# Staging and splitting the weights of a group-norm attention block: four buffers, query and key columns first, and the first normalising on three engines

**Profiler page.** The page is one execution under the profiler, slowest core; times in us unless marked ns, Lnnn a source line. Parts: engine busy times, 40 slices in busy tenths (PEclk is TensorE's granted clock), DMA queues, the critical chain, the costliest instruction groups (busy, mean ns, idle before and its releaser), DMA issues.

```text
span 3438.9 us, 93392 instructions
## 1 busy us (share of the span) xinstructions
PE 3328.4 (97%) x37040; PEld 1780.8 (52%) x37040; DVE 2631.3 (77%) x2277; ACT 2452.9 (71%) x2761; POOL 1525.2 (44%) x1019
## 2 busy tenths in 40 slices
PE   5999999999999999999999999999999999999998
PEld 2455555555555555555555455555555555555554
DVE  6878778777787777877777687876878778787775
ACT  2777777767777677776777777776777767777776
POOL 2443636345353453634436254353533626345442
PEclk9999999999999999999999999999999999999999
DMA  2222232232322423313223132222223231241231
GB/s 92 66 54 72 78 84 60 57 90 64 84 66 48 109 47 82 82 35 106 63 72 81 48 90 61 75 78 69 73 60 81 69 87 58 57 103 51 60 79 47
DMA packets 249869, 243.71 MB, mean 71 GB/s; under 512 B 159296, under 2 KB 159296, under 8 KB 249408
## 3 DMA queue, kind: packets, MB, share of 16 engines
q1 hardware_dynamic: 249408, 237.36, 27.3%
HBM read 69.22 MB, written 33.55 MB: 30 GB/s over the span
## 4 chain that ended last, share of the span: by engine, by line
PE 93%; issue 2%; ACT 2%; DVE 2%; POOL 0%; DMA 0%; SPq 0%; DVEq 0%; ACTq 0%; POOLq 0%
PE sc L892 12%; PE sc L893 12%; PE proj L800 12%; PE proj L802 12%; PE proj L801 12%; PE o_acc L908 8%; PE side L871 8%; PE o_acc L916 7%; PE o_acc L910 7%; ACT ph L527 1%; ACT p L520 1%; PE sc L800 1%; PE sc L801 1%; PE sc L802 1%; ACT vh L504 1%
## 5 line engine op out<-in xcount | busy, mean ns | idle before, releaser
L520 ACT ACTIVATE p<-sc 128x1024 f32<-128x1024 f32 x1024 | 1049.1, 1024 | 843.1 <-PE sc L893 832.2
L381 POOL TENSOR_TENSOR pl<-p,ph 128x1024 f16<-128x1024 f32 x252 | 539.1, 2139 | 1607.1 <-ACT ph L527 1603.9
L654 DVE TENSOR_REDUCE max_all<-side 128x2 f32<-128x2048 f32 x512 | 1169.5, 2284 | 67.1 <-PE side L871 66.9
L527 ACT ACTIVATE ph<-p 128x1024 f16<-128x1024 f32 x1024 | 1082.4, 1057 | 33.2
L671 DVE TENSOR_TENSOR pl<-p,ph 128x1024 f16<-128x1024 f32 x772 | 1025.8, 1329 | 22.8 <-ACT ph L527 22.8
L892 PE MATMUL sc<-q_cross,k_cross 128*128 128x512 f16 x2048 | 778.6, 380 | 30.6 <-issue 14.6
L893 PE MATMUL sc<-q_main,k_main 65*128 65x512 f16 x2048 | 780.7, 381 | 0.0
L908 PEld LDWEIGHTS o_acc<-vh,ph 128*128 128x128 f16 x8192 | 544.6, 98 | 278.1 <-issue 213.0
L908 PE MATMUL o_acc<-vh,ph 128*128 128x65 f16 x8192 | 635.9, 194 | 0.5 <-ACT ph L527 0.5
L910 PE MATMUL o_acc<-vl,ph 128*128 128x64 f16 x8192 | 630.8, 194 | 1.8 <-issue 1.8
L910 PEld LDWEIGHTS o_acc<-vl,ph 128*128 128x128 f16 x8192 | 533.1, 98 | 65.0 <-issue 2.6
(11 more groups left out here) (107 smaller groups left out, 3387.2 us busy)
## 6 DMA issues: line engine op xcount, KB each, us to landing
x_sb<-x SPq DMA_DIRECT2D x64, 512.0 KB, 6.6
stage<-x SPq DMA_DIRECT2D x120, 256.0 KB, 4.3
y<-stage SPq DMA_DIRECT2D x120, 256.0 KB, 2.0
q_cross<-nat_h SPq DMA_DIRECT2D x128, 128.0 KB, 2.3
q_cross<-nat_l SPq DMA_DIRECT2D x128, 128.0 KB, 2.3
k_cross<-nat_l SPq DMA_DIRECT2D x128, 128.0 KB, 2.6
k_cross<-nat_h SPq DMA_DIRECT2D x128, 128.0 KB, 2.7
q_main<-nat_h SPq DMA_DIRECT2D x128, 128.0 KB, 2.7
```

Of the source, the lines that this page charges most:

```text
L520: nc.scalar.activation(p32[:, s % 2, :, :], sc[:, :, :], ACT.Exp, scale=1.0 / MS).then_inc(exp_done, 1)
L527: nc.scalar.activation(ph[:, s % RING, :, :], p32[:, s % 2, :, :], ACT.Copy).then_inc(ph_done, 1)
L654: nc.vector.tensor_reduce(max_all[:, :, n], side[:, :, :, :].rearrange("p h k t -> p h (k t)"), axis=AX.X, op=ALU.max).then_inc(max_reduce ...
```

**Old kernel.**

| | before |
|---|---|
| median of three runs | 3440.42 us (3439.87 to 3443.06) |
| the profiled execution | 3440.79 us, span 3438.9 us |
| granted TensorE clock, mean | 0.996 |
| busy: TensorE, VectorE | 3328.4 us (97%), 2631.3 us (77%) |
| busy: ScalarE, GpSimd | 2452.9 us (71%), 1525.2 us (44%) |
| chain that ended last | TensorE 93%, issue 2%, ScalarE 2%, VectorE 2% |

**Reference program.**

```python
def group_norm(x, gamma, beta):
    xg = x.reshape(B, GROUPS, C // GROUPS, T)
    mean = xg.mean(axis=(2, 3), keepdims=True)
    var = xg.var(axis=(2, 3), keepdims=True)
    xn = (xg - mean) * jax.lax.rsqrt(var + EPS)
    return xn.reshape(B, C, T) * gamma[None, :, None] + beta[None, :, None]

def qkv_attention(qkv, num_heads):          # 8 heads of 64 channels
    q, k, v = jnp.split(qkv, 3, axis=1)
    ...                                     # q and k scaled by 64 ** -0.25
    w = jnp.einsum('bct,bcs->bts', q, k)
    w = jax.nn.softmax(w.astype(jnp.float32), axis=-1)
    return jnp.einsum('bts,bcs->bct', w, v).reshape(B, -1, T)

xn = group_norm(x.reshape(16, 512, 1024), gamma, beta)    # 32 groups, float32
qkv = jnp.einsum('oc,bct->bot', w_qkv, xn) + b_qkv[None, :, None]
h = qkv_attention(qkv, 8)
out = xn + jnp.einsum('oc,bct->bot', w_proj, h) + b_proj[None, :, None]
```

**Modification.** Raw weights are staged in four buffers (`p32`, `stage`, `ph`, `pl`), so no load waits for a split. All query and key columns are loaded ahead of the value columns and the output weights, and are split first. The first batch's channel tiles are normalised by GpSimd (0, 2), ScalarE (1) and VectorE (3), and the low parts are made by GpSimd (1, 3) and VectorE (0, 2). Three of the four small operations that form scale and shift go to VectorE. Semaphores for the normalised tiles are one for each tile. The output weights are split between the steps k = 0 to 4, and the sum of the value bias runs behind k = 5.

```diff
         def raw_w(c):
-            flat = (stage[:, :, :].rearrange("p a t -> p (a t)") if c % 2 else
-                    p32[:, :, :, :].rearrange("p s h t -> p (s h t)"))
-            return flat[:, 0:3 * C], flat[:, 3 * C:4 * C]
+            flat = (p32[:, :, :, :].rearrange("p s h t -> p (s h t)"), stage[:, :, :].rearrange("p a t -> p (a t)"),
+                    ph[:, :, :, :].rearrange("p s h t -> p (s h t)").bitcast(f32),
+                    pl[:, :, :, :].rearrange("p s h t -> p (s h t)").bitcast(f32))[c]
+            return flat[:, 0:2 * C], flat[:, 2 * C:3 * C], flat[:, 3 * C:4 * C]
...
             for c in range(CT):
                 sp.dma_start(x_sb[:, c, :], x_v[0, :, c, :]).then_inc(x_loaded[c], 16)
             for c in range(CT):
-                if c >= 2:
-                    sp.wait_ge(w_split_l, 2 * (c - 1))
-                sp.dma_start(raw_w(c)[0], wqkv_v[:, c, :]).then_inc(w_loaded[c % 2], 16)
-                sp.dma_start(raw_w(c)[1], wproj_v[:, c, :]).then_inc(w_loaded[c % 2], 16)
-            sp.wait_ge(w_split_l, 2 * CT)
+                sp.dma_start(raw_w(c)[0], wqkv_v[:, c, 0:2 * C]).then_inc(wqk_loaded[c], 16)
+            for c in range(CT):
+                sp.dma_start(raw_w(c)[1], wqkv_v[:, c, 2 * C:3 * C]).then_inc(wvp_loaded[c], 16)
+                sp.dma_start(raw_w(c)[2], wproj_v[:, c, :]).then_inc(wvp_loaded[c], 16)
+            sp.wait_ge(wv_lo, CT)
+            sp.wait_ge(wp_lo, CT)
             for j in range(CT):
                 sp.sem_inc(stage_free[j], 16)
...
-            affine_form(0)
-            for c in range(CT):
-                normalise(c)
-            for c in range(CT):
-                low_normalised(0, c)
+            pool.wait_ge(var_eps_done, 1)
+            nc.gpsimd.tensor_tensor(rstd[:, :], var_eps[:, :], minus_half[:, :], ALU.pow).then_inc(affine, 1)
+            pool.wait_ge(affine, 4)
+            normalise(0)
+            normalise(2)
+            low_normalised(0, 1)
+            low_normalised(0, 3)
             pool.wait_ge(bproj_ready, 1)
...
+            def wqk_high(c):
+                act.wait_ge(wqk_loaded[c], 16)
+                nc.scalar.activation(wq_h[:, c, 0:2 * C], raw_w(c)[0], ACT.Copy, scale=WS).then_inc(wqk_hi, 1)
+
+            def wv_high(c):
+                act.wait_ge(wvp_loaded[c], 32)
+                nc.scalar.activation(wq_h[:, c, 2 * C:3 * C], raw_w(c)[1], ACT.Copy, scale=WS).then_inc(wv_hi, 1)
+
+            def wp_high(c):
+                nc.scalar.activation(wp_h[:, c, :], raw_w(c)[2], ACT.Copy, scale=WS).then_inc(wp_hi, 1)
+
+            for c in range(CT - 1):
+                wqk_high(c)
+            act.wait_ge(affine, 4)
+            nc.scalar.activation(x_sb[:, 1, :], x_sb[:, 1, :], ACT.Identity, bias=gn_shift[:, 1:2],
+                                 scale=gn_scale[:, 1:2]).then_inc(xn_done[1], 1)
+            wqk_high(CT - 1)
+            for c in (1, 0, 3, 2):
+                high_normalised(0, c)
             for c in range(CT):
-                act.wait_ge(w_loaded[c % 2], 32 * (c // 2 + 1))
-                nc.scalar.activation(wq_h[:, c, :], raw_w(c)[0], ACT.Copy, scale=WS).then_inc(w_split_h, 1)
-                nc.scalar.activation(wp_h[:, c, :], raw_w(c)[1], ACT.Copy, scale=WS).then_inc(w_split_h, 1)
-                high_normalised(0, c)
+                wv_high(c)
             act.wait_ge(bias_ready, 1)
             for n in range(2 * QK):
                 qk_high(n // QK, n // QK, n % QK, sc[:, n % 2, :])
+                if n < CT:
+                    wp_high(n)
             for st in range(KT - 1):
                 v_high(0, 0, st, sc[:, st % 2, :])
-            act.wait_ge(w_split_l, 2 * CT)
+            act.wait_ge(wv_lo, CT)
+            act.wait_ge(wp_lo, CT)
...
+            def wqk_low(c):
+                dve.wait_ge(wqk_hi, c + 1)
+                nc.vector.scalar_tensor_tensor(out=wq_l[:, c, 0:2 * C], in0=raw_w(c)[0], scalar=WS, in1=wq_h[:, c, 0:2 * C],
+                                               op0=ALU.mult, op1=ALU.subtract).then_inc(wqk_lo, 1)
+
...
+            def first_affine():
+                tt = nc.vector.tensor_tensor
+                dve.wait_ge(affine, 1)
+                tt(gn_scale[:, :], rstd[:, :], gam[:, :], ALU.mult).then_inc(affine, 1)
+                dve.wait_ge(affine, 2)
+                tt(mean_sc[:, :], gmean[:, :], gn_scale[:, :], ALU.mult).then_inc(affine, 1)
+                dve.wait_ge(affine, 3)
+                tt(gn_shift[:, :], bet[:, :], mean_sc[:, :], ALU.subtract).then_inc(affine, 1)
+
+            def first_low(c):
+                dve.wait_ge(xh_done[c], 1)
+                nc.vector.tensor_tensor(xl[:, c, :], x_sb[:, c, :], xh[:, c, :], ALU.subtract).then_inc(xl_done[c], 1)
+
             gn_aggregate(0)
+            wqk_low(0)
             gn_center(0)
+            wqk_low(1)
             gn_var(0)
+            first_affine()
+            dve.wait_ge(affine, 4)
+            nc.vector.tensor_scalar(x_sb[:, 3, :], x_sb[:, 3, :], gn_scale[:, 3:4], gn_shift[:, 3:4],
+                                    ALU.mult, ALU.add).then_inc(xn_done[3], 1)
+            wqk_low(2)
+            wqk_low(3)
+            first_low(0)
+            first_low(2)
             for c in range(CT):
-                dve.wait_ge(w_split_h, 2 * c + 2)
-                nc.vector.scalar_tensor_tensor(out=wq_l[:, c, :], in0=raw_w(c)[0], scalar=WS, in1=wq_h[:, c, :],
-                                               op0=ALU.mult, op1=ALU.subtract).then_inc(w_split_l, 1)
-                nc.vector.scalar_tensor_tensor(out=wp_l[:, c, :], in0=raw_w(c)[1], scalar=WS, in1=wp_h[:, c, :],
-                                               op0=ALU.mult, op1=ALU.subtract).then_inc(w_split_l, 1)
-            dve.wait_ge(bv_summed, 1)
-            nc.vector.scalar_tensor_tensor(out=bproj[:, :], in0=o_acc[:, 0:CT], scalar=1.0 / (WS * WS), in1=bproj_raw[:, :],
-                                           op0=ALU.mult, op1=ALU.add).then_inc(bproj_ready, 1)
+                wv_low(c)
             for k in range(2 * KT):
                 if 0 < k <= 2 * QK:
                     qk_lower((k - 1) // QK, (k - 1) // QK, (k - 1) % QK, sc[:, (k - 1) % 2, :])
                 elif k > 0:
                     v_lower(0, 0, k - 1 - 2 * QK, sc[:, (k - 1) % 2, :])
+                if 0 < k <= CT:
+                    wp_low(k - 1)
+                if k == 6:
+                    dve.wait_ge(bv_summed, 1)
+                    nc.vector.scalar_tensor_tensor(out=bproj[:, :], in0=o_acc[:, 0:CT], scalar=1.0 / (WS * WS),
+                                                   in1=bproj_raw[:, :], op0=ALU.mult, op1=ALU.add).then_inc(bproj_ready, 1)
                 if 6 <= k < 14:
...
+            def sum_value_bias():
+                pe.wait_ge(wp_lo, CT)
+                pe.wait_ge(bv_split, 2)
+                for j in range(CT):
+                    cols = slice(j * P, (j + 1) * P)
+                    for part in range(2):
+                        last = three(o_acc[:, j:j + 1], lambda c: (wp_h[:, c, cols], wp_l[:, c, cols]),
+                                     lambda c: (bv_h[:, c:c + 1], bv_l[:, c:c + 1]), part)
+                last.then_inc(bv_summed, 1)
+
             gn_group_mean(0)
             pe.wait_ge(gmean_copied, 1)
             gn_group_var(0)
-            pe.wait_ge(w_split_l, 2 * CT)
-            pe.wait_ge(bv_split, 2)
-            for j in range(CT):
-                cols = slice(j * P, (j + 1) * P)
-                for part in range(2):
-                    last = three(o_acc[:, j:j + 1], lambda c: (wp_h[:, c, cols], wp_l[:, c, cols]),
-                                 lambda c: (bv_h[:, c:c + 1], bv_l[:, c:c + 1]), part)
-            last.then_inc(bv_summed, 1)
             pe.wait_ge(var_eps_done, 1)
             for k in range(2 * KT):
                 for part in range(2):
                     if k == 0:
-                        pe.wait_ge(xl_done, 2 * part + 2)
+                        pe.wait_ge(wqk_lo, 2 * part + 2)
+                        pe.wait_ge(xl_done[2 * part], 1)
+                        pe.wait_ge(xl_done[2 * part + 1], 1)
+                    if k == 2 * QK:
+                        pe.wait_ge(wv_lo, CT)
...
+                    if k == 5 and part == 1:
+                        sum_value_bias()
```

More of the change, by code:

```diff
@@ L131, in attention_block_kernel @@
         o_acc = pb("o_acc", [P, HALF], f32)
-        w_loaded = [sem(f"w_loaded{i}") for i in range(2)]
+        wqk_loaded = [sem(f"wqk_loaded{c}") for c in range(CT)]
+        wvp_loaded = [sem(f"wvp_loaded{c}") for c in range(CT)]
         small_loaded = sem("small_loaded")
@@ L136, in attention_block_kernel @@
         x_again = [sem(f"x_again{j}") for j in range(CT)]
-        w_split_h = sem("w_split_h")
-        w_split_l = sem("w_split_l")
+        wqk_hi, wqk_lo = sem("wqk_hi"), sem("wqk_lo")
+        wv_hi, wv_lo = sem("wv_hi"), sem("wv_lo")
+        wp_hi, wp_lo = sem("wp_hi"), sem("wp_lo")
         consts_ready = sem("consts_ready")
```

(39 more changed lines are left out.)

**Outcome.** The edit saved 0.58% of the run time.

The changed kernel takes 3420.91 us (median of six runs, 3416.76 to 3424.58), the kernel before, in the same comparison, 3440.14 us (six runs, 3438.37 to 3444.16). The ratio is 0.9942, 95% interval 0.9929 to 0.9954: 19.2 us less, by the interval 15.8 to 24.4.

A forecast was written before the change was run, and what follows sets the result against it. The prediction took TensorE, where the change acts, to be bound by the split weights: 14.3 us of earlier start less 1.9 us given back is 12.4 us, so 3428.0 us, with 3424.0 to 3432.5 in 8 of 10 cases.

The forecast's parts named there:

- TensorE waits for the split weights, so the weights set the start: Prologue: TensorE idles 23.34 us until the last low part, sums the value bias until 39.31 us, only then projects.
- The first projection starts near 25 us, 14.3 us earlier: Prologue: part 0 needs only tiles 0 and 1, so TensorE starts near 25 us instead of 39.31; part 1 hardly waits.
- Scale and shift: Prologue: expected known at about 18.1 us, left unchanged from the kernel before.
- 2.4 to 3.5: Prologue: GpSimd's expected us for normalising two tiles: 2.4, or up to 3.5 beside a busy VectorE.
- Given back: the bias sum, 1.3 us: The value bias sum, moved among the projections, was expected to take back 1.3 us of the earlier start.
- 0.6 us of slow pace: First projections: some three more matmuls starting 0.43 us apart instead of about 0.22, expected to cost 0.6 us.
- The slow pace stays for all eight query and key steps, 3445 us: Strongest way to no gain: some 80 more slow matmuls give back 17 us; time within 0.2% was given 0.06.
- a shift of the start is a shift of the end: From first projection to end: TensorE almost always busy, so the earlier start, less what is given back, saves 12.4 us.

**Why the prediction was right in its mechanism and too high in its time.**

The main cause of the measured gain is the earlier start of the first projection: 26.87 us instead of 39.31, which at the first reduction of row maxima, the first fixed point behind the projections of queries and keys, is 11.85 us. With the changed kernel held back until its first projection began at 39.11 us, the whole gain was gone (ratio to the kernel before 0.9997, interval 0.9987 to 1.0006). Run once more without the hold, it took 13.1 us less than the kernel before (ratio 0.9959).

Point by point:

- *TensorE waits for the split weights, so the weights set the start.* Right. With the weights staged in four buffers and GpSimd normalising alone as before, that reduction came 8.97 us earlier and the time fell by 8.0 us. With the normalising shared and the two buffers kept, the first projection still began at 35.27 us.
- *The first projection starts near 25 us, 14.3 us earlier.* Off by 1.9 us. Scale and shift came 0.6 us later than assumed (GpSimd begins at 18.76 instead of 18.13 us), and GpSimd needs 4.91 us for two tiles, not 2.4 to 3.5, because VectorE works beside it: a tile took it 1.18 us where VectorE had nothing to do (four in 4.72 us in the kernel before, in 4.71 us with the staging alone). For the 3.5 us the prediction gave no row. VectorE suffers as well: splitting 512 value columns took 2.61 us while GpSimd made its low part, and 0.68 us for the next tile once it had ended. The Trainium skill, "SBUF — State Buffer", section "Who interferes with whom", says that VectorE's instructions with two inputs in SBUF contend with GpSimd's that read it; these rows agree.
- *Given back: the bias sum, 1.3 us, and 0.6 us of slow pace.* The bias sum took 1.2 us in its new place (44.71 to 45.92 us). The slow pace did not grow: 9 matmuls at 0.43 us, not 14, then 0.22 us. That is chance: with nothing but the semaphores of the normalised tiles changed, the prologue of the kernel before had 8 of them. TensorE also waited 0.34 us ahead of part 1. The full pace comes where the trace's clock record begins, with full speed (31.05 us, and 45.25 us before); for the time ahead of it there is no record. The Trainium skill, "TensorE: Matmul & The Clock Gate", section "What's actually happening", says that the array's clock is halved until TensorE has been active; the two paces, for 512 columns, agree with 1.2 and 2.4 GHz. The sum of all this, 12.4 us, was 11.85 us at that first reduction. That it is so near is partly luck: the start came 1.9 us later than predicted, and 0.6 us were given back, not 1.9.
- *The slow pace stays for all eight query and key steps, 3445 us.* Did not happen: the full pace came 4.2 us behind the first projection.
- *TensorE is almost always busy from there to the end, so a shift of the start is a shift of the end: 3440.4 - 12.4 = 3428.0 us.* This is the step that failed, and in one term: time at half clock was put at nothing, as if the rest took the same in every execution. That the shift reaches the end was right, as the kernel held back shows. But the profiled pair differs by 7.5 us more behind that point. None of it lies in the other phases of the loop, which agree to 0.02 us. It lies in the six phases behind the loop's jumps back (4.75 us in all), in the rest of the first batch (1.1) and in the last batch (1.6), where TensorE has gaps of 1.5 to 2.7 us and the granted clock then falls to 0.50, that is 1.2 GHz, for 3.4 or 6.8 us in some executions. Such stretches sum to 23.9 us in the trace before and 13.7 us in the trace after; at half speed the difference of 10.2 us is worth about 5.1 us (an estimate), and the other 2.4 us stay unexplained. To take 12.4 us from 3440.4 us, the median of three runs, was to carry the half-clock time of the kernel before (23.9 us in its profiled run) over to the changed kernel. As a base it was high as well: the same kernel took 3437.0 us in 21 runs and 3435.7 us in 15 later ones. The changed kernel took 3420.9 and 3422.6 us, under the lower end of 3424.0 us both times.

What stays open: the gain was 19.2 us (interval 15.8 to 24.4) in the first comparison and 13.1 us (9.6 to 18.9) in the second. The runs show about 12 us of it as the earlier start. The rest goes with the granted clock: its mean was 0.9981 over the 11 runs of the changed kernel, 0.9975 and 0.9970 over 15 and 21 later runs of the kernel before. Counted as half a microsecond for each one at half clock, that is 6.5 us lost after and 9.6 us before; without them the mean spans of these runs differ by 12.0 instead of 15.1 us (an estimate). Whether the changed kernel has less time at half clock by chance, or because of its early start, was not settled; held back, it had 0.9970.

**What to carry to other kernels.**

In a kernel whose one engine is busy from its first real instruction to the end, as here, an earlier start of that instruction comes off the total almost in full (12.4 us of start were about 12 us of time): find the load that waits for a buffer, and lend it a buffer that is only needed later. Predict such a gain as a difference and put it on a base of many runs: here the base moved by 4.5 us between comparisons, a quarter to a third of the gain. And look at every restart of a loop: here the order in which a queue's large loads and the engines' code came to the DMA engines decided whether TensorE stood 2 or 6 us.

**What the runs showed of the hardware that was not expected.**

At the restart of the loop the engines need code that comes by DMA, and large loads delay it: in the 48 restarts of all traces TensorE began again 2.7 to 3.5 us behind the start of a 16 KB packet of code. With one semaphore for each normalised tile in the kernel before, and nothing else, SyncE issued 2 MB of loads 3.2 us ahead of TensorE's last matmul instead of 0.6 to 0.9 us; TensorE's gaps rose from 2.3 to 2.6 us to 3.9 to 6.2 us, and the kernel from 3437.0 to 3458.1 us. With the loads issued behind four small copies it took 3435.5 us again (the kernel before 3435.7 us beside it). The same semaphores are part of the change, where they cost nothing that is seen: there SyncE's loads come 0.1 us ahead of to 0.3 us behind that matmul. Why SyncE restarts sooner in one program than in the other was not tried.

The clock also falls behind short gaps. In the kernel before TensorE stood for 2.25 us from 708.0 us on, and the granted clock was 0.51 from 710.8 to 714.2 us; after the change it stood for 1.48 us from 117.6 us on, and the clock was 0.50 from 119.8 us, for 3.4 us. Behind other such gaps it stayed full.
